# Moving work at the seam between routing and experts

### What is the reference?

```python
x = input_emb.reshape(G, T, H)                     # G = 2 groups, T = 2048, H = 256
router_logits = jnp.einsum('gth,he->gte', x, w_router)
gate, idx = jax.lax.top_k(_softmax(router_logits), 2)
mask = jax.nn.one_hot(idx, E)                      # E = 8 experts
mask_kt = jnp.swapaxes(mask, 1, 2).reshape(G, 2 * T, E)
pos = jnp.cumsum(mask_kt, axis=1) * mask_kt - 1.0
...
disp_k = jax.nn.one_hot(pos, C) * mask[..., None]  # C = 160 places
dispatch = disp_k.sum(axis=2)
combine = jnp.einsum('gtk,gtkec->gtec', gate, disp_k)
expert_in = jnp.einsum('gtec,gth->egch', dispatch, x)
h = jax.nn.relu(jnp.einsum('egch,ehf->egcf', expert_in, wi))
expert_out = jnp.einsum('egcf,efh->egch', h, wo)
y = jnp.einsum('gtec,egch->gth', combine, expert_out)
```

### What was edited?

- `give(0)`, which makes `given` of group 0, stands at the head of batch 7 on VectorE, ahead of `rows(7)`, and no longer behind the last batch.
- Of the four pieces of `one_hot(0)` the first comes ahead of, and the other three behind, a new step `take_last_x`: VectorE, not ScalarE, takes the second turned half of the last batch, and TensorE writes this half to another bank of PSUM, so that it does not wait until ScalarE has taken the first half.
- `one_hot(1)` makes three of its four pieces on VectorE. The last eight tables are made by ScalarE: eight times `Square(place - number)` into `apart`, and one `Relu(1 - x)` over the eight.
- The low part of the first expert's weights is made in four pieces, the first of them ahead of `keep_ids(1)` and three behind it.
- The stores of `x_dram` and of `sum_dram` count on one semaphore, and GpSimd waits for both before it fetches.

```diff
--- before.py
+++ after.py
@@ -1555,7 +1555,7 @@
     tri, ones = mp.sb("tri", [P, P], BF16), mp.sb("ones", [P, P], BF16)
     posk, m1 = mp.sb("posk", [P, MGROUPS, PAIRS]), mp.sb("m1", [P, TILES])
     gate_parts, gate_rest = mp.sb("gate_parts", [P, 3, PAIRS], BF16), mp.sb("gate_rest", [P, PAIRS])
-    idf = mp.sb("idf", [P, 2, 2, EXPERTS])
+    idf, apart = mp.sb("idf", [P, 2, 2, EXPERTS]), mp.sb("apart", [P, 8, CAP])
     pA_both = ph.ps("pA", [P, 2, 4, P])
     pA = [pA_both[:, i, :, :] for i in two]
     pO = [ph.ps(f"pO{i}", [P, 4, P]) for i in two]
@@ -1596,7 +1596,7 @@
     pI = [pZ, pX[:, 0, :]]
     shifted, exped, mask_ready, p_made, p_taken = (mp.sig(n) for n in ("shifted", "exped", "mask_ready", "p_made", "p_taken"))
     given_ready, hot_ready, ids_made, x_id_ready = (mp.sig(n) for n in ("given_ready", "hot_ready", "ids_made", "x_id_ready"))
-    sum_out = mp.sig("sum_out")
+    placed = mp.sig("placed")
     x_kept, x_out, tables_ready = mp.sig("x_kept"), mp.sig("x_out"), mp.sig("tables_ready")
 
     block = ctx.enter_context(nc.Block(no_gpsimd_drain=True))
@@ -1624,9 +1624,8 @@
         for b in range(BATCH):
             sp.wait_ge(x_kept.sem, x_kept.after(b + 1))
             sp.dma_start(x_rows[b], net.x_res[:, b * TPB:(b + 1) * TPB, :]).then_inc(x_out.sem, 16)
-            sp.dma_start(sum_rows[b], net.x_res[:, b * TPB:(b + 1) * TPB, :]).then_inc(sum_out.sem, 16)
-        sp.wait_ge(x_out.sem, x_out.after(16 * BATCH))
-        sp.wait_ge(sum_out.sem, sum_out.after(16 * BATCH))
+            sp.dma_start(sum_rows[b], net.x_res[:, b * TPB:(b + 1) * TPB, :]).then_inc(x_out.sem, 16)
+        sp.wait_ge(x_out.sem, x_out.after(32 * BATCH))
 
     @block.gpsimd
     def _(pool):
@@ -1662,7 +1661,7 @@
                 row_roots(LAST - 1)
             if b == 3:
                 row_roots(LAST)
-        pool.wait_ge(x_out.sem, x_out.after(16 * BATCH))
+        pool.wait_ge(x_out.sem, x_out.after(32 * BATCH))
         pool.wait_ge(x_id_ready.sem, x_id_ready.after(1))
         for e in two:
             fetch_rows(net, pool, e, 0)
@@ -1766,12 +1765,16 @@
         def turn_x(b, k):
             if k == 0:
                 pe.wait_ge(x_kept.sem, x_kept.after(b + 1))
-            if b or k:
+            last = (b, k) == (BATCH - 1, 1)
+            if last:
+                pe.wait_ge(aT_ready.sem, aT_ready.after(BATCH))
+            elif b or k:
                 pe.wait_ge(xT_ready.sem, xT_ready.after(2 * b + k))
             else:
                 pe.wait_ge(summed.sem, summed.after(4 * UNITS))
+            bank = pX[:, 1, :] if last else pZ
             for t in range(TPB):
-                mm = pe.transpose(pZ[:, t * P:(t + 1) * P], net.x_res[:, b * TPB + t, k * P:(k + 1) * P], net.table["ident"])
+                mm = pe.transpose(bank[:, t * P:(t + 1) * P], net.x_res[:, b * TPB + t, k * P:(k + 1) * P], net.table["ident"])
             mm.then_inc(z_turned.sem, 1)
 
         def logits(b):
@@ -1804,7 +1807,9 @@
                 pe.wait_ge(xT_ready.sem, xT_ready.after(2 * BATCH))
             pe.wait_ge(given_ready.sem, given_ready.after(g + 1))
             for n in range(PAIRS):
-                if n % 8 == 0:
+                if n == PAIRS - 8 and g:
+                    pe.wait_ge(tables_ready.sem, tables_ready.after(3))
+                elif n % 8 == 0:
                     pe.wait_ge(hot_ready.sem, hot_ready.after(4 * g + n // 8 + 1))
                 what = given[:, g, n, :, :].rearrange("p v e -> p (v e)")
                 pe.matmul(pI[g][:, 0:WORDS * EXPERTS], hot[:, n, 0:P], what, start=(n == 0), stop=(n == PAIRS - 1), skip_group_check=True)
@@ -1990,12 +1995,20 @@
         for b in range(BATCH):
             body(b)
         take_x(BATCH - 1, 0)
-        take_x(BATCH - 1, 1)
         exp(1)
 
         act.wait_ge(net.w_in[0].sem, net.w_in[0].after(32))
         nc.scalar.activation(net.wih[:, :, :], net.wi[0][:, :, :], ACT.Copy).then_inc(net.wi_high.sem, 1)
         nc.scalar.activation(net.woh[:, :, :], net.wo[0][:, :, :], ACT.Copy).then_inc(net.wo_high.sem, 1)
+
+
+        act.wait_ge(ids_made.sem, ids_made.after(1))
+        act.wait_ge(placed.sem, placed.after(1))
+        for n in range(PAIRS - 8, PAIRS):
+            ins = nc.scalar.activation(apart[:, n - PAIRS + 8, :], slots, ACT.Square, bias=posk[:, 1, n:n + 1], scale=-1.0)
+        ins.then_inc(row_squared.sem, 1)
+        act.wait_ge(row_squared.sem, row_squared.after(TILES + 1))
+        nc.scalar.activation(hot[:, PAIRS - 8:PAIRS, :], apart[:, :, :], ACT.Relu, bias=net.table["ones"][:, 0:1], scale=-1.0).then_inc(tables_ready.sem, 1)
 
     @block.vector
     def _(dve):
@@ -2185,17 +2198,32 @@
             dve.tensor_tensor(pos[:, :, :].rearrange("p n e -> p (n e)"), pC, mask[:, g, :, :, :].rearrange("p k t e -> p (k t e)"), ALU.mult)\
                 .then_inc(p_taken.sem, 1)
             dve.wait_ge(p_taken.sem, p_taken.after(g + 1))
-            dve.tensor_reduce(posk[:, g, :], pos[:, :, :], AX.X, ALU.add).then_inc(steps.sem, 1)
-            dve.wait_ge(steps.sem, steps.done(1))
-
-        def one_hot(g):
+            ins = dve.tensor_reduce(posk[:, g, :], pos[:, :, :], AX.X, ALU.add).then_inc(steps.sem, 1)
+            dve.wait_ge(steps.sem, steps.done(1))
+            if g:
+                dve.sem_inc(placed.sem, 1)
+
+        def one_hot(g, parts):
 
             if g:
                 dve.wait_ge(ids_made.sem, ids_made.after(g))
             numbers = slots.rearrange("p (a c) -> p a c", a=1).broadcast_to([P, 8, CAP])
-            for q in range(4):
+            for q in parts:
                 places = posk[:, g, 8 * q:8 * q + 8].rearrange("p (n a) -> p n a", a=1).broadcast_to([P, 8, CAP])
                 dve.tensor_tensor(hot[:, 8 * q:8 * q + 8, :], numbers, places, ALU.is_equal).then_inc(hot_ready.sem, 1)
+
+        def low_part(q):
+            if q == 0:
+                dve.wait_ge(net.wi_high.sem, net.wi_high.after(1))
+            cols = slice(q * DIM, (q + 1) * DIM)
+            ins = dve.tensor_tensor(net.wil[:, :, cols], net.wi[0][:, :, cols], net.wih[:, :, cols], ALU.subtract)
+            if q == 3:
+                ins.then_inc(net.wi_split.sem, 1)
+
+        def take_last_x():
+            dve.wait_ge(z_turned.sem, z_turned.after(2 * BATCH))
+            dve.wait_ge(l_made.sem, l_made.after(BATCH - 1))
+            dve.tensor_copy(xT[:, 1, :], pX[:, 1, :]).then_inc(xT_ready.sem, 1)
 
         def keep_ids(g):
 
@@ -2222,6 +2250,9 @@
             dve.wait_ge(steps.sem, steps.done(1))
 
         def body(b):
+            if b == GB + 3:
+                dve.wait_ge(route_in.sem, route_in.after(16))
+                give(0)
             rows(b)
             if b == GB + 1:
                 choose(0, (1,))
@@ -2269,18 +2300,19 @@
         sum_heads(LAST, 3)
         for b in range(BATCH):
             body(b)
-        dve.wait_ge(route_in.sem, route_in.after(16))
-        give(0)
-        one_hot(0)
+        one_hot(0, (0,))
+        take_last_x()
+        one_hot(0, (1, 2, 3))
         keep_logits(BATCH - 1)
         choose(1)
         give(1)
         keep_ids(0)
         place(1)
-        one_hot(1)
+        one_hot(1, (0, 1, 2))
+        low_part(0)
         keep_ids(1)
-        dve.wait_ge(net.wi_high.sem, net.wi_high.after(1))
-        dve.tensor_tensor(net.wil[:, :, :], net.wi[0][:, :, :], net.wih[:, :, :], ALU.subtract).then_inc(net.wi_split.sem, 1)
+        for q in range(1, 4):
+            low_part(q)
 
 
 def load_expert(net, sp, e, p):
```

### What did one profiled run look like?

How to read it: one execution, slowest core, us unless ns; L and a number is a source line. 1 busy time by engine, 2 the same in 40 slices (tenths; PEclk the granted TensorE clock), 3 DMA queues, 4 the chain that set the end, 5 groups by cost and what they waited for, 6 DMA issues and landing times. The chain is left out here.

```text
span 956.1 us, 23195 instructions
## 1 busy us (share of the span) xinstructions
PE 840.6 (88%) x8838; PEld 693.9 (73%) x8838; DVE 617.8 (65%) x1405; ACT 478.6 (50%) x991; POOL 256.1 (27%) x323
## 2 busy tenths in 40 slices
PE   5999999999899999998999889889888828999970
PEld 4777787777567777766777778776666728999960
DVE  2576767777567777777555425678765784666626
ACT  2443343444377777766964334544653212545425
POOL 1256545212112222223000000013231131565444
PEclk9999999999999999999999989999988767999995
DMA  8500000000000000001466344443222200747429
GB/s 310 172 18 17 16 16 17 22 16 2 1 1 2 1 1 1 2 1 56 133 184 189 96 115 108 118 122 133 89 89 89 88 20 23 214 132 210 123 36 344
DMA packets 76429, 79.56 MB, mean 83 GB/s; under 512 B 22592, under 2 KB 66496, under 8 KB 75968
## 3 DMA queue, kind: packets, MB, share of 16 engines
q1 hardware_dynamic: 71376, 72.36, 24.3%
q0 software_dynamic: 3968, 5.25, 3.1%
q10 hardware_dynamic: 1008, 0.91, 0.3%
HBM read 50.71 MB, written 27.79 MB: 82 GB/s over the span
## 5 line engine op out<-in xcount | busy, mean ns | idle before, releaser
L713 DVE TENSOR_TENSOR r_prob<-r_pS,const 128x512 f32<-128x512 f32 x128 | 79.4, 682 | 37.1 <-PE r_pS L540 37.1
L1087 DVE SCALAR_TENSOR_TENSOR f_gl<-att_res,small_first,f_gh 128x512 fp32r<-128x512 f32 x64 | 47.3, 747 | 35.7 <-ACT f_gh L1012 33.4
L941 PE MATMUL f_pY<-wpjT,f_gh 128*128 128x256 f32 x256 | 65.4, 290 | 0.4 <-DVE f_gl L1087 0.4
L942 PE MATMUL f_pY<-wpjT,f_gl 128*128 128x256 f32 x256 | 62.7, 279 | 0.0
L1347 PEld LDWEIGHTS q_bank<-q_xT,att_res 128*64 128x64 f32 x1024 | 57.2, 140 | 7.2 <-issue 4.2
L2500 ACT ACTIVATE e_hh<-e_pH 128x320 fp32r<-128x320 f32 x64 | 26.2, 434 | 70.3 <-PE e_pH L2425 70.0
L1347 PE MATMUL q_bank<-q_xT,att_res 128*64 128x128 f32 x1024 | 60.8, 279 | 0.0
L2386 POOL DMA_INDIRECT sum_dram<-e_yo,y_id x24 | 43.1, 1796 | 64.4 <-ACT e_yo L2519 49.0
L941 PEld LDWEIGHTS f_pY<-wpjT,f_gh 128*128 128x128 f32 x256 | 48.1, 188 | 15.9 <-issue 13.4
L1006 ACT ACTIVATE att_res<-f_pH 128x512 f32<-128x512 f32 x64 | 38.1, 595 | 38.5 <-PE f_pH L926 37.8
L837 POOL TENSOR_SCALAR t_ey<-t_es 128x8 f32<-128x8 f32 x4 | 0.8, 203 | 197.6 <-ACT t_sqrow L1903 197.6
(11 more groups left out here) (302 smaller groups left out, 2370.5 us busy)
## 6 DMA issues: line engine op xcount, KB each, us to landing
kv_dram<-att_res SPq DMA_DIRECT2D x32, 256.0 KB, 3.6
t_ring<-kv_dram SPq DMA_DIRECT2D x128, 64.0 KB, 2.3
wi<-L_ffn_wi SPq DMA_DIRECT2D x8, 1024.0 KB, 5.1
wo<-L_ffn_wo SPq DMA_DIRECT2D x8, 1024.0 KB, 7.6
x_res<-L_attn_x SPq DMA_DIRECT2D x8, 512.0 KB, 5.1
q_dram<-att_res SPq DMA_DIRECT2D x8, 512.0 KB, 3.0
t_q<-q_dram SPq DMA_DIRECT2D x64, 64.0 KB, 2.8
x_dram<-x_res SPq DMA_DIRECT2D x8, 512.0 KB, 3.0
```

The lines of the kernel that those rows point to most:

```text
L713: dve.tensor_tensor(prob[t % 2][:, r, :, :], pS[r][:, :, :], dec[:, r, :, :], ALU.mult)\
L941: pe.matmul(out, gh[c % 4][:, cols], net.wpjT[:, c, :], start=(c == 0 and t % 2 == 0), stop=False, skip_group_check=True)
L942: mm = pe.matmul(out, gl[c % 4][:, cols], net.wpjT[:, c, :], start=False, stop=(c == NH - 1), skip_group_check=True)
L1087: dve.scalar_tensor_tensor(out=gl[c % 4][:, :], in0=g[c][:, :], scalar=net.lnw[:, c:c + 1], in1=gh[c % 4][:, :], op0=ALU.mult, op1=ALU.sub ...
```

### What were the times without the change?

| what | us |
|---|---|
| median of three runs | 958.89 |
| the profiled execution's own time | 957.79 |
| its span | 956.1 |
| busy: TensorE matmul, VectorE, ScalarE, GpSimd | 840.6, 617.8, 478.6, 256.1 |
| VectorE, making of the one-hot tables, two groups of 4 pieces | 5.70 each |
| from the start of `give(0)` (755.24) to the first product of the third phase (793.39) | 38.15 |

### What was expected?

VectorE was taken to set the time from 755.24 us until group 1's row numbers stand. Gains of 1.35 and 1.4 us summed to 2.8 of 958.9 us, giving 956.1 us, range 953.0 to 958.8.

### What happened to the run time?

The edit hardly moved the run time (-0.4%).

The changed kernel took 952.75 us (median of 20 runs, 946.61 to 955.27) against 956.72 us for the kernel before in the same 20 rounds (952.2 to 962.02). The ratio is 0.996, with a 95% interval of 0.9943 to 0.9978: 3.8 us less, between 2.1 and 5.5.

What follows compares the result with a forecast made beforehand.

Steps and rivals of the forecast that it cites:

- the low part of the weights: First expert's weights on VectorE: first piece, about 0.6 us, fits under TensorE's last table products, others end in time; no gain counted.
- the fetch's 5.04 us: Behind group 1's row numbers: the fetch of the experts' rows, 5.04 us, hangs on those numbers with TensorE idle.
- The head of the seam: First term, around the last batch: `give(0)` falls into a VectorE pause and `take_last_x` takes its place; net gain 1.35 us.
- ScalarE's tables: Second term, group 1's tables: one piece leaves VectorE, ScalarE makes it just in time in about 4.0 us; 1.4 us gained.
- one for one, as long as nothing else comes last: From 755.24 us to group 1's row numbers: whatever VectorE loses from its list is gained in full, unless something else ends last.
- The clock: After the seam, TensorE's granted clock may shift the forecast time by 1 to 2 us either way.
- The base: Whole kernel before the change: the 958.9 us from which the forecast gain was taken off.

### Why was the prediction right in its direction and wrong in its size?

It was forecast that the kernel gets 2.8 us faster, all by VectorE's shorter list at the seam, and that it ends at 956.1 us (953.0 to 958.8). It got 3.8 us faster (2.1 to 5.5) and ended at 952.75 us. The times alone do not refute the 2.8 us, which lie inside that interval. That the terms of the sum were off is shown by the traces.

**The main cause of the outcome:** TensorE can begin to turn the first expert's rows 31.15 us after the last batch's norm has begun, and not after 35.78, 4.6 us sooner. Of this, 1.7 to 1.8 come from the new head of the seam (with the old head put back alone the row fetch began 1.77 us later), 0.6 to 0.7 from the tables that ScalarE makes (with all tables back on VectorE it began 0.60 us later), and the largest share, 2.0 to 2.3, from the cutting of the weights' low part: with one piece put back alone the rows were turned 1.97 us later, and the kernel before with nothing but the four pieces turned them 2.27 us sooner.

**The step that failed** is the one on the low part of the weights: "The first low part, about 0.6 us, fits under TensorE's last products with the tables. The other three end before the experts need them", with no term in the sum. Both sentences are true of VectorE's own list. But the prediction took the fetch's 5.04 us for a fixed price behind the row numbers, and it was not. Behind the row numbers GpSimd makes two fetches for the first expert. VectorE's single instruction of 2.29 us began 0.3 us ahead of the second one, and this fetch got on only behind it: 2.83 us on GpSimd instead of 0.96. With the low part in four, two and one piece the fetch took 1.23, 1.76 and 2.83 us, and 0.96 with the single piece moved behind the rows' landing. So of the 2.2 us that the 5.04 shrank by, 1.6 are the fetch's own time on GpSimd; the other 0.6 pass between the rows' last transfer and TensorE's start, and no run explains them.

The Trainium skill, "SBUF — State Buffer", section "Who interferes with whom", states that a VectorE instruction with two SBUF inputs contends with a GpSimd instruction that reads SBUF, and that the port pair which the two engines share is an exclusive lock. The traces agree as far as the fetch goes: `wil<-wi,wih` and `m_hot<-m_route,m_posk` have two SBUF inputs, and fetches that began 0.28 us or more behind one of them ended 0.8 to 0.95 us after it. The other way round they do not show it: in the experts' phase a `wil` instruction that began 0.2 us behind a fetch's start took its usual 2.28 us, and the fetch 1.03 to 1.05. The same section reports that a `tensor_tensor` did not stall a DMA in its probe; for these indirect fetches, which take their row numbers from SBUF, the measurement differs, and it decides. No run put a long VectorE instruction with a single SBUF input beside the fetch, so that the two inputs matter is not shown here.

**The head of the seam** was put at 1.35 us and gave 1.77. The mechanism was as told: `give(0)` disappeared in VectorE's pause, and the last norm came 9.71 us behind the one ahead of it, as before (9.70). The wait ahead of the last half was put at 0.7 us and was 0.30, since TensorE was through with both halves 1.9 us after the norm's end and not 2.3.

**ScalarE's tables** were put at 1.4 us and gave 0.6 to 0.7. ScalarE was in time, as forecast: 4.05 us for its nine steps, where about 4.0 were estimated. But it ends almost together with VectorE's third piece (0.24 us ahead), so TensorE has two pieces of tables left to multiply behind the last of them, and VectorE gets the result 1.55 us behind it instead of 0.91; the handing over adds 0.1 (from the start of `place(1)` to the tables 1.02 us, against 0.91). The prediction had counted what VectorE loses as gained "one for one, as long as nothing else comes last"; TensorE did. That this share gains at all is read from traces alone: with all tables on VectorE the ratio to the kernel before was 0.9933 (0.9906 to 0.996), no worse than the changed kernel's 0.996.

**The clock** was given 1 to 2 us either way, and the first expert's 48 matmuls took 9.13 us against 10.06. In the three traces in which the turning of the rows begins 31.2 to 31.7 us behind the norm they took 8.82 to 9.13 us, and 9.49 to 10.06 in the five in which it begins at 32.9 or later. So it goes with when the rows come, but no run isolates it, and how much of the 0.93 us the change may claim stays open.

**The base** was off as well: 958.89 us was the median of three runs, and in the 20 rounds of the comparison the same kernel took 956.72. The forecast of 2.8 us less from there would have been 953.9. So of the 3.35 us between forecast and time, 2.2 are the high starting point and 1.2 the gain (the two medians lie 3.97 us apart). In the traces the gain was missed by more, and in both directions: 0.4 too little for the head, 0.7 to 0.8 too much for the tables, and 2.0 to 2.3 left out with the low part. That 2.8 came as near to the timed 3.8 as it did was in part luck.

### What carries over to other kernels?

A stretch that the chain of waits shows as DMA behind a GpSimd fetch may be VectorE's doing: compare the fetch's own duration on GpSimd with that of its neighbours (2.83 against 0.95 to 1.01 us here) and look at what VectorE began just ahead of it. Work that VectorE has in hand beside such a fetch is best in short pieces, since the fetch waits only for the one in flight (1.23 us with pieces of 0.6, 2.83 with one of 2.3). Putting it off to the end of a phase is no way out where the next phase waits for the engine: with the one piece held back until the rows had landed, TensorE turned them 2.7 us after their landing. And when a piece of work is shared out to a second engine so that both end together, the consumer has both shares left at the end: count its time too.

### What did the runs show of the hardware that was not expected?

- An indirect DMA fetch of 64 rows took 0.96, 1.23, 1.76 and 2.83 us on GpSimd, beside no VectorE instruction and beside one of 0.6, 1.2 and 2.3 us, with two SBUF inputs, that had begun 0.3 us ahead of it.
- Which of the two begins first decides. In the experts' phase of all eight traces a fetch that began 0.2 us ahead of a 2.28 us instruction took 1.03 to 1.05 us, and one that began some 1.1 us into it 1.96 to 1.99 us. The instruction took 2.28 us beside both. In these traces the border lies between 0.02 and 0.28 us: the one fetch that began only 0.02 us behind an instruction was not held up either (0.95 us).
- Behind a fetch so held up TensorE also started later than the fetch's own delay explains: from the fetch's end on GpSimd to the turning of the rows it was 2.2 us behind the 2.3 us instruction (787.24 to 789.49), and 1.6 in the changed kernel (777.62 to 779.26). The transfer itself was not later: it began 0.7 us behind the fetch's end in both and lasted 0.3. The other 0.6 us lie behind it, in both traces with the single piece beside the fetch and in no other, and no run explains them.
- Eight kernels alike up to the last norm, but for the place of `give(0)`, reached it after 748.1 to 756.8 us, one trace each. The mean granted clock of those profiled runs was 0.937 to 0.951, highest in the one with 748.1 and lowest in the one with 756.8.
- The clock's return for a few microseconds inside the seam stands in the three traces with the old head of the seam and in none of the five with the new one. Its lack cost little: VectorE bounds that stretch.
